# Two routing stages reworked: ranks by tile sums and a mask, the token table built in four parts, gates in a later table, the first gather moved into the routing

## The diff under test

Five things differ. Ranks: TensorE counts each (expert, tile) pair with two one-column matmuls, VectorE spreads the counts over 128 columns, and two matmuls with a constant mask (`behind`, made by GpSimd) add the counts of earlier tiles; 31 shifted matmuls and 32 count matmuls go. The chain on VectorE is reordered, with some short operations dropped or moved into waits, and it no longer waits for GpSimd's constants at its start. `in_row` is made last and in four quarters, and TensorE multiplies each quarter as it stands. In routing 1 the token table has two parts instead of six; the gates go through a second table after it. Expert 0's gather and half of its weights' low parts are issued inside routing 1, and experts 1 start their first product after three transposed tiles instead of five. Attention 0 and 1 only have semaphores merged. The diff, cut to its core:

```diff
-        hot_all = sb("hot_all", [P, NT, E], BF16)
+        hot_all = sb("hot_all", [P, E, NT], BF16)
+        by_tile = hot_all[:, :, :].rearrange("p e i -> p i e")
...
-        ones = sb("ones", [P, P], BF16)
+        ones = sb("ones", [P, 1], BF16)
+        behind = sb("behind", [P, CHUNKS, NT + 1, E], BF16)
+        sums = sb("sums", [P, CHUNKS, P], BF16)
...
-            pool.memset(lower[:], 1.0).then_inc(pool_chain, 1)
-            pool.wait_ge(pool_chain, turn)
+            pool.memset(behind[:], 1.0)
+            pool.memset(lower[:], 1.0).then_inc(consts_ready, 1)
+            pool.wait_ge(consts_ready, 2 * turn - 1)
 
             pool.affine_select(out=lower[:], in_=lower[:], compare_op=ALU.is_gt, fill=0.0, base=0,
-                               pattern=[[1, P]], channel_multiplier=-1).then_inc(consts_ready, 1)
+                               pattern=[[1, P]], channel_multiplier=-1)
+
+            pool.affine_select(out=behind[:], in_=behind[:], compare_op=ALU.is_ge, fill=0.0, base=0,
+                               pattern=[[P, CHUNKS], [0, NT + 1], [-NT, E]], channel_multiplier=1
+                               ).then_inc(pool_chain, 1)
...
+            pool.sem_inc(consts_ready, 1)
+            if gather:
+                pool.wait_ge(tokens_ready, 1)
+                gather(pool)
 
         @block.tensor
         def _(pe):
-            pe.wait_ge(consts_ready, turn)
+            def table(ps, k, q, rows, start, stop):
+                for i in range(q * QT, (q + 1) * QT):
+                    last = pe.matmul(ps, in_row[k][:, i, :], rows[:, i, :, :].rearrange("p a t -> p (a t)"),
+                                     start=(start and i == 0), stop=(stop and i == NT - 1))
+                return last
+
+            pe.wait_ge(consts_ready, 2 * turn)
             pe.wait_ge(hot_ready, turn)
-            h2 = hot_all[:, :, :].rearrange("p i e -> p (i e)")
-
-            for s in range(1, NT):
-                pe.matmul(rank_ps[:, s * E:NT * E], ones[:], h2[:, 0:(NT - s) * E], start=(s == 1), stop=False,
-                          skip_group_check=True)
-            pe.matmul(rank_ps[:, 0:NT * E], lower[:], h2, start=False, stop=True, skip_group_check=True)
-            for i in range(NT):
-                last = pe.matmul(count_ps[:, 0:E], ones[:], hot_all[:, i, :], start=(i == 0), stop=(i == NT - 1))
+            by_expert = hot_all[:, :, :].rearrange("p e i -> p (e i)")
+            for h in range(CHUNKS):
+                last = pe.matmul(count_ps[:, h:h + 1], by_expert[:, P * h:P * (h + 1)], ones[:],
+                                 start=True, stop=True)
+            last.then_inc(ranks_done, 1)
+            pe.matmul(rank_ps[:, 0:NT * E], lower[:], by_tile,
+                      start=True, stop=False, skip_group_check=True)
+            pe.wait_ge(sums_ready, turn)
+            for h in range(CHUNKS):
+                last = pe.matmul(rank_ps[:, 0:(NT + 1) * E], sums[:, h, :],
+                                 behind[:, h, :, :].rearrange("p i e -> p (i e)"),
+                                 start=False, stop=(h == CHUNKS - 1), skip_group_check=True)
             last.then_inc(ranks_done, 1)
...
+                    pe.wait_ge(rows_ready, rows_before + NQ * k + q + 1)
+                    last = table(token_ps[:, 0:2 * TILES], k, q, in_tile[k], k == 0, k == K - 1)
             last.then_inc(tokens_done, 1)
+            if CAP is not None:
+                pe.wait_ge(sems.gates_placed, 1)
+                for q in range(NQ):
+                    last = table(count_ps[:, 0:PARTS * TILES], 0, q, gate_tile, True, True)
+                last.then_inc(tokens_done, 1)
...
-            dve.wait_ge(consts_ready, turn)
...
+                if K == 1:
+                    chain.step(dve.tensor_tensor(by_tile, per_expert(iota_e[:]), per_token(m1[:]), ALU.is_equal))
+                    dve.wait_ge(chain.sem, chain.base + chain.n)
+                    dve.sem_inc(hot_ready, 1)
...
+                dve.tensor_tensor(by_tile, hot[0][:], hot[1][:], ALU.add).then_inc(hot_ready, 1)
                 link(dve.tensor_tensor(m1[:], r.gates[0][:], r.gates[1][:], ALU.add))
                 link(dve.tensor_scalar(m2[:], m1[:], 1e-12, None, ALU.max))
                 link(dve.reciprocal(m3[:], m2[:]))
+            dve.wait_ge(ranks_done, 2 * turn - 1)
+            dve.tensor_copy(sums[:], count_ps[:, 0:CHUNKS].rearrange("p (c a) -> p c a", a=1).to_broadcast([P, CHUNKS, P])
+                            ).then_inc(sums_ready, 1)
+            if K == 2:
                 for k in range(K):
                     link(dve.tensor_tensor(r.gates[k][:], r.gates[k][:], m3[:], ALU.mult))
-                dve.tensor_tensor(hot_all[:], hot[0][:], hot[1][:], ALU.add).then_inc(hot_ready, 1)
-            else:
-                dve.tensor_copy(hot_all[:], hot[0][:]).then_inc(hot_ready, 1)
-            dve.wait_ge(ranks_done, turn)
+            if CAP is not None:
+                link(dve.tensor_scalar(m1[:], m1[:], float(E), float(CAP), ALU.add, ALU.mult))
+                link(dve.tensor_scalar(first[:], iota_e[:], float(E), float(CAP), ALU.add, ALU.mult))
+                link(dve.tensor_scalar(upto[:], first[:], float(CAP), 1.0 / P, ALU.add, ALU.mult))
...
                     link(dve.tensor_tensor(t2[:], hot[k][:], ranks, ALU.mult))
                     link(dve.tensor_reduce(m2[:], t2[:], AX.X, ALU.add))
-                    link(dve.tensor_scalar(m3[:], m2[:], float(CAP), None, ALU.is_lt))
-                    link(dve.tensor_tensor(r.gates[k][:], r.gates[k][:], m3[:], ALU.mult))
-                    link(dve.tensor_tensor(m1[:], m1[:], m3[:], ALU.mult))
-                    link(dve.tensor_copy(r.slot[k][:, 0:NT], m1[:]))
-                    link(dve.tensor_scalar(m3[:], m3[:], -FAR, FAR, ALU.mult, ALU.add))
+                    chain.step(dve.tensor_scalar(m3[:], m2[:], float(CAP), FAR, ALU.is_ge, ALU.mult))
+                    link(dve.tensor_tensor(m1[:], m1[:], m2[:], ALU.add))
                     link(dve.tensor_tensor(m1[:], m1[:], m3[:], ALU.add))
-                else:
-                    link(dve.tensor_copy(r.slot[k][:, 0:NT], m1[:]))
-
-                link(dve.tensor_copy(mi[:], m1[:]))
-                link(dve.tensor_scalar(ti[:], mi[:], P.bit_length() - 1, None, ALU.logical_shift_right))
-                link(dve.tensor_scalar(bi[:], mi[:], P - 1, None, ALU.bitwise_and))
-                link(dve.tensor_copy(tf[:], ti[:]))
+                    link(dve.tensor_copy(slot_i[:], m1[:]))
+                    where = slot_i[:]
+                chain.step(dve.tensor_scalar(ti[:], where, P.bit_length() - 1, None, ALU.logical_shift_right))
+                link(dve.tensor_scalar(bi[:], where, P - 1, None, ALU.bitwise_and))
+                chain.step(dve.tensor_copy(tf[:], ti[:]))
                 link(dve.tensor_copy(bf[:], bi[:]))
-                link(dve.tensor_tensor(in_row[k][:], bf[:, :].rearrange("p (i a) -> p i a", a=1).to_broadcast([P, NT, P]),
-                                       iota_p[:, :].rearrange("p (a q) -> p a q", a=1).to_broadcast([P, NT, P]),
-                                       ALU.is_equal))
...
-                if CAP is None:
-                    dve.sem_inc(rows_ready, 1)
-                else:
-                    chain.step(dve.tensor_copy(in_tile[k][:, :, 2, :], in_tile_f[:]))
-                    link(dve.tensor_copy(m1[:], r.gates[k][:]))
-                    for part in range(3):
-                        link(dve.tensor_copy(gate_part[:], m1[:]))
-                        chain.step(dve.tensor_tensor(m1[:], m1[:], gate_part[:], ALU.subtract))
-                        link(dve.tensor_tensor(in_tile[k][:, :, 3 + part, :], in_tile_f[:],
-                                               gate_part[:, :].rearrange("p (i a) -> p i a", a=1)
-                                               .to_broadcast([P, NT, TILES]), ALU.mult))
-                    dve.sem_inc(rows_ready, 1)
+                for q in range(NQ):
+                    at = slice(q * QT, (q + 1) * QT)
+                    dve.tensor_tensor(in_row[k][:, at, :],
+                                      bf[:, at].rearrange("p (i a) -> p i a", a=1).to_broadcast([P, QT, P]),
+                                      iota_p[:, :].rearrange("p (a q) -> p a q", a=1).to_broadcast([P, QT, P]),
+                                      ALU.is_equal).then_inc(rows_ready, 1)
 
...
-            dve.wait_ge(tokens_done, turn)
+            dve.wait_ge(tokens_done, tables_before + 1)
             link(dve.tensor_copy(token_f[:], token_ps[:, TILES:2 * TILES]))
-            link(dve.scalar_tensor_tensor(r.token[:, 0:TILES], token_ps[:, 0:TILES], float(P), token_f[:],
-                                          ALU.mult, ALU.add))
-            if CAP is not None:
-
-                link(dve.tensor_scalar(token_f[:], token_ps[:, 2 * TILES:3 * TILES], -FAR, FAR, ALU.mult, ALU.add))
+            if CAP is None:
```

(158 more changed lines are left out.)

67 lines of the change are left out of this document (33 added, 34 removed).

## The computation

```python
# layer 0: the two best of 8 experts for each token, gates made to sum to 1
raw_gate = softmax(einsum('btd,de->bte', x, gate)); topk_scores, topk_idx = top_k(raw_gate, 2)
gate_topk = mask * raw_gate / sum
h = relu(einsum('btd,edh->beth', x, W1) + b1); out = sum_e gate_topk * (h @ W2 + b2)
# layer 1: the best of 8 experts; an expert takes the first `capacity` tokens that chose it
probs = softmax(tokens @ gate_w.T); expert_idx = argmax(probs)
ranks = cumsum(one_hot(expert_idx), axis=0) - 1.0          # over all 4096 tokens
keep = (ranks < capacity) * mask                           # capacity = ceil(1.25 * 4096 / 8) = 640
expert_out = relu(dispatch @ w1 + b1) @ w2 + b2; ans = probs * keep * expert_out, back at the token
```

## Baseline

| | us |
|---|---|
| median of 3 runs | 1495.93 (1494.6 to 1499.55) |
| the profiled execution's own time | 1480.61 |
| its span | 1478.9 |
| TensorE matmul busy | 1245.4 (84%) |
| VectorE busy | 805.6 (54%) |
| GpSimd busy | 549.8 (37%) |
| mean granted TensorE clock | 0.928 of full |

### One profiled run, no edit

How to read it: one execution, slowest core, us unless ns; L and a number is a source line. 1 busy time by engine, 2 the same in 40 slices (tenths; PEclk the granted TensorE clock), 3 DMA queues, 4 the chain that set the end, 5 groups by cost and what they waited for, 6 DMA issues and landing times. The chain is left out here.

```text
span 1478.9 us, 22023 instructions
## 1 busy us (share of the span) xinstructions
PE 1245.4 (84%) x6723; PEld 958.4 (65%) x6724; DVE 805.6 (54%) x1606; ACT 605.2 (41%) x1150; POOL 549.8 (37%) x626
## 2 busy tenths in 40 slices
PE   5889897239999999986689999999998339999996
PEld 3234344226666666643478888888887229989996
DVE  4685755642222222244467777877765356666662
ACT  2433332002112112133356666666665206666562
POOL 2110100012222222231577777787766223323311
PEclk9998988559999999999699999999999659999998
DMA  5000001931221122200001111111111424433300
GB/s 163 4 1 29 28 1 44 326 128 61 61 64 60 61 64 60 57 12 15 29 18 52 43 54 54 55 54 48 48 38 40 176 73 168 144 107 109 113 14 7
DMA packets 71624, 99.04 MB, mean 67 GB/s; under 512 B 13787, under 2 KB 58459, under 8 KB 71167
## 3 DMA queue, kind: packets, MB, share of 16 engines
q1 hardware_dynamic: 59071, 65.71, 13.3%
q0 software_dynamic: 11648, 32.14, 7.3%
q10 hardware_dynamic: 832, 0.26, 0.1%
HBM read 67.74 MB, written 31.46 MB: 67 GB/s over the span
## 5 line engine op out<-in xcount | busy, mean ns | idle before, releaser
L1503 POOL TENSOR_TENSOR a1m_rstd<-a1m_var,a1m_power 128x18 f32<-128x18 f32 x39 | 126.6, 3247 | 87.0 <-DVE a1m_var L1806 87.0
L1127 ACT ACTIVATE e_hT<-e_hT_ps 128x512 f32<-128x512 f32 x72 | 43.2, 600 | 248.2 <-PE e_hT_ps L1083 248.1
L1605 PE MATMUL a_y_ps<-a_vwo,a1m_eT 128*128 128x256 f32 x640 | 144.5, 381 | 0.0
L1105 PE MATMUL e_y_ps<-e_w,e_hT 128*128 x576 | 133.3, 384 | 0.0
L1091 PE MATMUL e_h_ps<-e_w,e_xT 128*128 x288 | 131.5, 600 | 0.9 <-ACT e_xT L1121 0.9
L1605 PEld LDWEIGHTS a_y_ps<-a_vwo,a1m_eT 128*128 128x128 f32 x640 | 120.0, 191 | 15.2
L1105 PEld LDWEIGHTS e_y_ps<-e_w,e_hT 128*128 128x128 f32 x576 | 106.5, 190 | 15.1
L1157 DVE TENSOR_TENSOR e_y<-e_y_ps,e_b_b 128x256 f32<-128x256 f32 x72 | 30.6, 425 | 143.6 <-PE e_y_ps L1105 143.6
L2022 PE MATMUL e_y_ps<-e_w_hi,e_hT_hi 128*128 128x256 f32 x320 | 92.5, 289 | 12.8 <-DVE e_hT_lo L2153 12.8
L2000 POOL DMA_INDIRECT out_dram<-e_y,e_target x40 | 42.9, 1072 | 162.3 <-DVE e_y L2172 162.3
L1151 DVE TENSOR_TENSOR e_h<-e_h_ps,e_b_b 128x512 f32<-128x512 f32 x72 | 49.8, 692 | 96.4 <-PE e_h_ps L1091 96.4
(11 more groups left out here) (276 smaller groups left out, 3046.6 us busy)
## 6 DMA issues: line engine op xcount, KB each, us to landing
x_sb<-in_L_ffn_w_dram SPq DMA_DIRECT2D x16, 1024.0 KB
y_scratch<-e_y SPq DMA_DIRECT2D x72, 128.0 KB, 1.8
xn_scratch<-a0m_xn SPq DMA_DIRECT2D x4, 1024.0 KB, 4.5
e_w<-in_L_ffn_W_dram SPq DMA_DIRECT2D x2, 2048.0 KB, 10.4
e_w<-in_L_ffn_W_dram SPq DMA_DIRECT2D x4, 1024.0 KB, 15.4
xm_scratch<-a1m_xn SPq DMA_DIRECT2D x32, 128.0 KB, 1.7
xm_scratch<-x_sb SPq DMA_DIRECT2D x32, 128.0 KB
out_dram<-x_sb SPq DMA_DIRECT2D x32, 128.0 KB
```

Of the source, the lines that this page charges most:

```text
L1105: last = pe.matmul(y_ps[:, b, 0:D], hT[:, b, j * P:(j + 1) * P], w2[:, j, es[b], :], start=(j == 0), stop=(j == HC - 1))
L1503: pool.tensor_tensor(rstd[:, b, :], var[:, b, :], power[:], ALU.pow).then_inc(rstd_ready, 1)
L1605: last = pe.matmul(y_ps[:, t % 2, 0:D], eT[:, j, :], vwo[:, n, j, :], start=(j == 0), stop=(j == JT - 1))
```

## On the chip

The kernel now needs 1.4% less time.

The kernel with the change takes 1474.13 us (median of 4 runs, 1472.72 to 1476.53), beside 1495.26 us for the kernel before (4 runs, 1490.21 to 1499.55). The ratio is 0.9862, with a 95% interval of 0.9828 to 0.9895, that is 15.7 to 25.7 us of 1495.26.

What follows compares the result with a forecast made beforehand. Both routings were taken as serial stretches paced by VectorE's dependent chain while TensorE idles. About 8 us from routing 0 and net 13.5 from routing 1 sum to 21.5 us: 1495.93 to about 1474 us, range 1466 to 1481.

Steps and rivals of the forecast that it cites:

- Both routings are serial and their gain reaches the end nearly in full: Both routings: the whole program waits on VectorE's dependent chain, so what it loses should leave the end nearly in full.
- Routing 0 gives about 8 us: Routing 0: shorter start and rank waits, table matmuls under other work, moved gate operations and dropped casts; together about 8 us.
- The loads of the expert weights are done before the earlier end of the routing: Routing 0's end: no DMA runs at 298 to 304 us, so expert weights don't take the gain back.
- Routing 1 and the start of experts 1: net 13.5 us: Routing 1 to experts 1: tokens at about 1183 us instead of 1199.4, first product about 1200 instead of 1215.95; net 13.5.
- The gather lands behind the gate work: Routing 1: gathers land near 1192 us, behind the second table holding the block until about 1195; transposes start about 1196.
- the two late tiles stall TensorE for 2 us: Start of experts 1: two late tiles stall the first product for 2 us, and TensorE warms up later.
- The feared loss of 25 us: First expert: split start keeps TensorE at 0.50, gathers collide with weight loads; some 25 us lost, 1499 us; slower 0.02.

Runs made afterwards that it cites:

- the first routing alone: Changed kernel with the old routing 1 and the old experts 1 put back; 1487.56 us, ratio 0.9941 to the kernel before.
- the second alone: Changed kernel with the old routing 0 put back; 1477.28 us beside a median of 1496.14 before, ratio 0.9852.

## Looking back

### Why the prediction held, and where one term was too large

The time was forecast at 1474 us, in a range of 1466 to 1481; it came out at 1474.13. The main cause is that two serial stretches in front of the experts became shorter: by the traces, 5.6 us come from the first routing (6.6 in the routing, 1.1 given back at the first product behind it) and 13.2 us from the second up to the end of the program. With the first routing alone the kernel took 0.9941 of the time before, and its new routing 0 took 41.60 us as in the full change; with the second alone it took 0.9852, and routing 1 with the start of its experts took 38.0 us instead of 52.6.

- *Both routings are serial and their gain reaches the end nearly in full.* It did: the rest of experts 0 moved by 0.3 us, the rest of experts 1 lost 1.5.
- *Routing 0 gives about 8 us: shorter waits at the start and for the ranks, table matmuls under other work, four gate operations moved into a wait, some casts dropped.* This is the term that was mis-sized: the routing lost 6.64 us. The waits did what was said: the start wait went from 1.79 to 0.33 us, the stretch from the one-hot sum to the first use of the ranks from 4.73 to 1.88, and from the last compare for `in_row` to the tokens it came to 2.2, where the last table alone had taken 3.79. But the sum took every operation that stays at its old price, and four of them rose, from 0.42 us each to 0.88, 0.69, 1.15 and 1.27, together 2.3 us. A further 1.06 us went at the start of experts 0: the first gather is issued 3.5 us behind the stage's start instead of 0.5, and a second gather that returned sooner (2.9 us from its issue to the transposes, 5.9 before) made up for part of it. So this term gave 5.6 us, not 8.
- *The loads of the expert weights are done before the earlier end of the routing.* They were: no DMA ran from 304 to 307 us, just before the new end of the routing.
- *Routing 1 and the start of experts 1: net 13.5 us.* Measured 13.2. The tokens were put 19.6 us behind the routing's start and came at 21.3; the first product was put at 36.6 and came at 37.85, where it had been at 52.55. The same four kinds of operation rose here too, by 2.4 us together.
- *The gather lands behind the gate work.* The transposes waited 0.30 us for the bias copy and none for the DMA. It was closer than forecast: the landing was put 28.6 us behind the routing's start, and the last of the five gathers was only issued at 30.0; but the first product needs three of them, and the third was issued at 26.3. With the gather put back behind the routing the transposes waited 9.68 us, and by the trace routing 1 to the end took 308.9 us instead of 302.3. So 6.6 of the 13.2 us are the hidden gather, with the low parts of its expert's weights (what the rounded high part leaves) and the three-tile start that go with it, and the rest the shorter routing. The times of that run, at 0.9872 of the time before (0.9811 to 0.9933), are too coarse to show this split.
- *With only three of five tiles transposed at the start, the two late tiles stall TensorE for 2 us, and its clock rises later.* The second product group began 1.8 us after the end of the first, and the products shortened from 0.47 to 0.32 us, with the granted clock, 9.5 us after the first one instead of 4.9; what follows the first product took 1.5 us longer, all told, where the sum had some 2.5. The feared loss of 25 us, with the clock at 0.50 through much of the first expert, did not come.

By its terms the forecast was 21.5 us, and the stages give 18.8. The median of the times fell by 21.1, with an interval of 15.7 to 25.7 that holds both; the agreement to a tenth of a microsecond is not earned by the sum. The two profiled executions differ by only 6.2 us, since the stages that were left alone took 12.6 us longer in the one after. The code of the change is not the cause: the set-up of attention 1 took 57.3 us in the old code in one run, with idle copies at the end of routing 0, and 49.2 in the new attention code with the old routings, and that kernel's time was 0.999 of the time before (0.9956 to 1.0024). The four traces with a changed routing all have the long set-up and only one of the four without, so eight traces can't exclude that the change makes it likelier. But it was the two profiled executions of the kernel before that were unusual: they took 1480.6 and 1481.1 us at a mean granted clock of 0.928 and 0.929. Of its timed runs beside the experiments one is like them (1481.2 us, 0.929); 24 others took 1490.6 to 1507.0 us at 0.907 to 0.921.

Open: why the first gather of experts 0 is issued later. In all three traces with the new routing 0, GpSimd waits 3.0 to 3.2 us between the index copy and the gather, beside 0.46 before. The kernel before and the one after:

```profile
311.91 1.16 POOL L1064 DMA_INDIRECT e_xg<-xn_scratch,e_index  x1 [0.46 <-POOL e_index L1063]
```

```profile
311.35 2.02 POOL L1127 DMA_INDIRECT e_xg<-xn_scratch,e_index  x1 [3.04 <-issue]
```

Nothing in the profile releases that wait, and no run was made on it.

### What to carry to other kernels

Where the index of a gather and a weight of its result come out of one table, make the index first, send the gather, and make the weights under its latency: here 6.6 us, by the traces, hung on sending it inside the routing, with the low parts and the three-tile start that came with it. Build a one-hot tensor in parts and multiply each as it stands, so that only the last part's matmuls lie behind the compare. And compare two traces stage by stage before the totals are read: here 12.6 us of difference in untouched stages hid two thirds of the gain in a single pair.

### What the hardware showed that was not expected

**VectorE waits for GpSimd's mask.** In the kernel after, GpSimd's selects on the mask (first fence) run beside VectorE's chain (second fence); the line of the chain comes again for the second choice, with GpSimd idle. Both are timelines of routing 0:

```profile
269.25 1.11 POOL L810 TENSOR_SCALAR_AFFINE_SELECT r_behind<-r_behind 128x528 bf16<-128x528 bf16 x1
270.43 1.11 POOL L814 TENSOR_SCALAR_AFFINE_SELECT r_behind<-r_behind 128x528 bf16<-128x528 bf16 x1
```

```profile
270.59 1.15 DVE L887 TENSOR_TENSOR r_t<-r_t,r_iota_e 128x256 f32<-128x256 f32 x1
...
271.78 0.42 DVE L888 TENSOR_REDUCE r_m<-r_t 128x32 f32<-128x256 f32 x1
...
274.06 0.43 DVE L887 TENSOR_TENSOR r_t<-r_t,r_iota_e 128x256 f32<-128x256 f32 x1
```

The product of 1.15 us begins under the second select and ends at 271.74, 0.20 after it (271.54); with GpSimd idle the same product takes 0.43. Two more operations of the chain end 0.20 us after a select in this way, at 0.88 and 0.69 us, and the same three do so in routing 1, at 0.85, 0.69 and 1.15 us, 0.20 or 0.21 us after a select. A reduction, with one input, took 0.42 under a select as after it. The Trainium skill, page "SBUF — State Buffer", section "Who interferes with whom", states that a VectorE instruction with two SBUF inputs contends with a GpSimd instruction that reads SBUF, and calls the pair of ports that both share an exclusive lock. The trace agrees: 1.15 us against 0.43. It seems to go the other way round too, in routing 1, where GpSimd's copy of five indices took 1.11 us under VectorE's weight split, beside 0.19 before. No run was made with the mask prepared earlier.

**A transposed write of 256 bf16 numbers takes 1.27 us.** The one-hot sum is now written by expert, so that neighbours in the operation lie 32 numbers apart; in order it took 0.42. GpSimd is idle by then in both routings, so this is not the same wait.

**The granted clock falls behind two short waits, or not, with the same program.** In attention 1's set-up it went from 1.00 (2.4 GHz) to 0.50 (1.2 GHz) in the kernel after and stayed there for some 17 us, with TensorE busy all through (busy time by stretch of that kernel: length; PE, PEld, DVE, ACT, POOL; granted clock; DMA share; GB/s):

```profile
670.00:685.00 15.00, 15.00 (x44) 7.49 (x48) 7.70 (x13) 3.05 (x6) 0.00 (x0) 0.50 0.00 1
```

Just before, TensorE had waited twice, for 0.29 and 0.89 us:

```profile
664.55 0.78 PE L1382 MATMUL a1s_k_ps<-a1s_rstd,a1s_to_head 16*128 16x308 f32 x2 [0.29 <-DVE a1s_k_n L1448]
...
666.22 1.13 PE L1368 MATMUL a1s_o_ps<-a_space,a1s_v_pairs 128*128 128x256 f32 x4 [0.89 <-ACT a_vwo L1424]
```

The second wait ended at 666.22, and the clock was 1.00 from 667 to 668 us and 0.60 from 668 to 669. But all eight traces have these two waits, to 0.02 us, also the three in which the clock stays at 1.00, and up to the fall the set-up of the kernel after runs as that of the kernel before, to 0.01 us a step. Five of eight traces have the fall, each about 2 us behind the second wait, and each pays 8.0 to 8.2 us. Attention 0 varied from 263.1 to 274.8 us, and there too the granted clock differs: from 120 to 140 us it was 0.83 in the kernel before and 0.66 in the one after. What decides it was not found.
